# Query squares summed from two fp16 halves, and layer norms moved within VectorE's list, in a gated cross-attention layer with routed experts

### What does this kernel compute?

```python
def rmsnorm(x, g, eps=1e-5):
    var = jnp.mean(jnp.square(x), axis=-1, keepdims=True)
    return x * jax.lax.rsqrt(var + eps) * g
q = rmsnorm((hidden @ Wq).reshape(B, Sq, H, D), gq)
k = rmsnorm((enc @ Wk).reshape(B, Skv, H, D), gk)
v = (enc @ Wv).reshape(B, Skv, H, D)
attn = softmax(einsum('bqhd,bkhd->bhqk', q, k) / sqrt(D))
out = einsum('bhqk,bkhd->bqhd', attn, v).reshape(B, Sq, H * D) @ Wo
...
x = x + tanh(g_xattn) * xattn(layernorm(x), ctx)      # the function above
x = x + tanh(g_ffn) * ffn(layernorm(x))               # top-1 of 8 experts, and a shared one
```

### What was edited?

The sum of the query squares is made from two fp16 halves. ScalarE squares the query twice, scaled by 0.25 before the square: once into fp32, once into fp16. GpSimd subtracts the fp16 from the fp32 square and writes the rest as fp16. TensorE sums both halves in one accumulation, against a column of ones that is now fp16. The fp32 squares have one buffer instead of two, so ScalarE waits until GpSimd has read the head before. GpSimd's subtraction for head n+4 is the last step of its period n, and the squares that it needs come from ScalarE's period n+1.

On VectorE a new step Y stands between A and T3. It takes the statistics and norms of the next batch's tokens, and the layer norm of the feed-forward part, which before stood behind the last step of the list. The feed-forward part's statistics are now taken one batch after the tokens are finished (two tokens in period 14, aggregated in 15), not all in the last batch; the roots stand in period 5 of the last batch, and two tokens are normalised in each of its periods 6 to 12, where before four stood in each of periods 12 to 15.

```diff
-    DVE_STEPS = "T0 O D T1 {0} M0 L E T2 {1} F A T3 {2} M1 W {3} {4}"
+    DVE_STEPS = "T0 O D T1 {0} M0 L E T2 {1} F A Y T3 {2} M1 W {3} {4}"
...
-        one_col = sb("one_col", [P, 2], F32)
+        one_col = sb("one_col", [P, 4], F16)
-        q_sq = sb("q_sq", [P, 2, SQ], F32, att)
+        q_sq = sb("q_sq", [P, SQ], F32, att)
+        q_sq16 = sb("q_sq16", [P, 2, SQ], F16, att)
...
+            def query_squares(b, h):
+                n = b * H + h
+                pool.wait_ge(q_sq_s, n + 1)
+                pool.wait_ge(rq_ps, n + 2)
+                pool.wait_ge(q_sq_hi, n + 1)
+                pool.sem_inc(paced_pool, 1)
+                pool.tensor_tensor(q_sq16[:, 1, :], q_sq[:, :], q_sq16[:, 0, :], ALU.subtract).then_inc(q_sq_lo, 1)
...
+                if there(b, h, 4):
+                    query_squares(*at(b, h, 4))
...
                 pe.wait_ge(qp_lo_s, n + 1)
-                pe.sem_inc(paced_pe, 1)
+                pe.wait_ge(q_sq_lo, n + 1)
                 for t in range(QT):
-                    m = pe.matmul(SUM_PS[:, 2 * t + u:2 * t + u + 1], q_sq[:, u, t * P:(t + 1) * P], one_col[:, 0:1],
-                                  start=True, stop=True)
+                    sums, tokens = SUM_PS[:, 2 * t + u:2 * t + u + 1], slice(t * P, (t + 1) * P)
+                    pe.matmul(sums, q_sq16[:, 0, tokens], one_col[:, 0:1], start=True, stop=False)
+                    m = pe.matmul(sums, q_sq16[:, 1, tokens], one_col[:, 0:1], start=False, stop=True)
...
-                act.wait_ge(rq_ps, n + 1)
+                act.wait_ge(q_sq_lo, n)
+                act.wait_ge(rq_ps, n + 2)
                 act.wait_ge(qp_ps, n + 1)
                 act.wait_ge(q_ps, n + 1)
-                act.activation(q_sq[:, u, :], Q_BANK[:, 0:SQ], ACT.Square).then_inc(q_sq_s, 1)
+                act.activation(q_sq[:, :], Q_BANK[:, 0:SQ], ACT.Square, scale=Q_SCALE).then_inc(q_sq_s, 1)
+                act.activation(q_sq16[:, 0, :], Q_BANK[:, 0:SQ], ACT.Square, scale=Q_SCALE).then_inc(q_sq_hi, 1)
...
-                dve.tensor_scalar(rs3[:, 0, :], SUM_PS, D * EPS, None, ALU.add).then_inc(rq_mean, 1)
+                dve.tensor_scalar(rs3[:, 0, :], SUM_PS, 1.0 / Q_SCALE ** 2, D * EPS, ALU.mult, ALU.add).then_inc(rq_mean, 1)
...
+            NORM_ORDER = [*range(2, NT - QT), 0, 1]
-            def last_batch(h):
-                per = -(-(NT - QT) // 7)
-                if 4 <= h < 11:
-                    ln_stat(range(per * (h - 4), min(per * (h - 3), NT - QT)))
-                elif h == 11:
-                    ln_aggregate(range(NT - QT))
+            def finished_tokens(b, h):
+                done = range((b - 1) * QT, b * QT)
+                if h == (14 if b < B - 1 else 3):
+                    ln_stat(done)
+                if h == (15 if b < B - 1 else 4):
+                    ln_aggregate(done)
+                if b == B - 1 and h == 5:
                     dve.wait_ge(ln_aggr, NT - QT)
                     token_rsqrt(0, NT - QT)
-                elif 12 <= h < 16:
-                    for t in range(4 * (h - 12), min(4 * (h - 11), NT - QT)):
+                if b == B - 1 and 6 <= h < 14:
+                    for t in NORM_ORDER[2 * (h - 6):2 * (h - 5)]:
                         token_norm(t)
+            def between_scores(b, h):
+                if h == STATS_AT and prepares(b + 1):
+                    tokens_stats(b + 1)
+                if h == NORM_AT and prepares(b + 1):
+                    tokens_norm(b + 1)
+                if 1 <= b < B:
+                    finished_tokens(b, h)
...
+                    elif kind == "Y":
+                        between_scores(b, h)
...
-                if h == STATS_AT and prepares(b + 1):
-                    tokens_stats(b + 1)
-                if h == NORM_AT and prepares(b + 1):
-                    tokens_norm(b + 1)
-                if is_batch(b, B - 1):
-                    last_batch(h)
```

### Where does the old version spend its time?

How to read it: one execution, slowest core, us unless ns; L and a number is a source line. 1 busy time by engine, 2 the same in 40 slices (tenths; PEclk the granted TensorE clock), 3 DMA queues, 4 the chain that set the end, 5 groups by cost and what they waited for, 6 DMA issues and landing times.

```text
span 1973.1 us, 41323 instructions
## 1 busy us (share of the span) xinstructions
PE 1865.4 (95%) x13346; PEld 1301.9 (66%) x13346; DVE 1478.9 (75%) x3275; ACT 1356.3 (69%) x1970; POOL 1013.9 (51%) x1544
## 2 busy tenths in 40 slices
PE   6899999999999999999999999999999999788998
PEld 3456676666766676766766676666666777565565
DVE  4677877888778877887888788887888778855334
ACT  4677777777777777777777777777777777543332
POOL 3256664566465754675466646664566544413003
PEclk8999999999999999999999999999999999899999
DMA  5389999999999999999999999989998999967113
GB/s 188 115 197 224 229 193 223 220 235 197 231 198 236 199 234 203 227 225 202 222 225 231 203 222 221 235 192 214 221 231 177 214 240 235 200 134 302 46 57 97
DMA packets 929376, 399.29 MB, mean 202 GB/s; under 512 B 874753, under 2 KB 902545, under 8 KB 928017
## 3 DMA queue, kind: packets, MB, share of 16 engines
q1 hardware_dynamic: 918992, 364.18, 87.5%
q0 software_dynamic: 10176, 32.51, 5.2%
HBM read 153.30 MB, written 25.20 MB: 90 GB/s over the span
## 4 chain that ended last, share of the span: by engine, by line
PE 80%; DVE 7%; issue 4%; POOL 4%; ACT 3%; SPq 1%; DMA 1%; DVEq 0%; POOLq 0%; ACTq 0%
PE bank L352 17%; PE bank L353 16%; PE bank L354 16%; PE score_banks L352 9%; PE score_banks L354 8%; PE score_banks L353 8%; POOL pq_lo L678 3%; DVE sp L1455 3%; PE bank L903 1%; ACT pq_hi L1204 1%; SPq L509 1%; DVE ht_lo L1640 1%; PE bank L845 1%; DMA rk_bcast<-keys_inverse_norms 1%; PE bank L1040 1%
## 5 line engine op out<-in xcount | busy, mean ns | idle before, releaser
L1455 DVE CUSTOM_DVE_ANT_0 sp<-score_banks,rk_bcast 128x802 f32<-128x802 f32 (+1 forms) x512 | 507.0, 990 | 252.0 <-PE score_banks L354 232.4
L678 POOL TENSOR_TENSOR pq_lo<-sp,pq_hi 128x1601 f16<-128x1601 f32 x128 | 414.2, 3236 | 528.1 <-ACT pq_hi L1204 528.1
L352 PE MATMUL bank<-pt_hi,ctx_hi 128*128 128x256 f16 (+1 forms) x1664 | 454.6, 273 | 7.1 <-issue 7.1
L354 PE MATMUL bank<-pt_hi,ctx_lo 128*128 128x256 f16 (+1 forms) x1664 | 454.2, 273 | 0.0
L353 PE MATMUL bank<-pt_lo,ctx_hi 128*128 128x256 f16 (+1 forms) x1664 | 454.1, 273 | 0.0
L1197 ACT ACTIVATE sp<-sp,nbias,rq 128x1601 f32<-128x1601 f32 x256 | 439.6, 1717 | 17.7 <-DVE nbias L1465 16.3
L1147 ACT ACTIVATE k_sq<-bank 128x512 f32<-128x512 f32 (+1 forms) x416 | 248.0, 597 | 271.1 <-PE bank L354 249.1
L1204 ACT ACTIVATE pq_hi<-sp 128x1601 f16<-128x1601 f32 x256 | 393.4, 1537 | 50.6 <-DMA pt_lo<-pq_lo 47.6
L352 PE MATMUL score_banks<-ctxt_hi,qp_hi 128*128 128x401 f16 (+1 forms) x1024 | 343.1, 335 | 29.8 <-DVE mx L1455 29.7
L353 PE MATMUL score_banks<-ctxt_lo,qp_hi 128*128 128x401 f16 (+1 forms) x1024 | 341.9, 334 | 0.0
L354 PE MATMUL score_banks<-ctxt_hi,qp_lo 128*128 128x401 f16 (+1 forms) x1024 | 341.8, 334 | 0.0
(11 more groups left out here) (274 smaller groups left out, 3166.1 us busy)
## 6 DMA issues: line engine op xcount, KB each, us to landing
rk_bcast<-keys_inverse_norms SPq DMA_DIRECT2D x128, 800.5 KB, 5.6
split_weights<-w POOLq DMA_DIRECT2D x54, 256.0 KB, 5.4
w<-split_weights SPq DMA_DIRECT2D x8, 1536.0 KB, 17.4
w_f<-_L_ffn_gate_up_proj_dram POOLq DMA_DIRECT2D x32, 256.0 KB, 5.7
ctx_f<-in_ctx_dram SPq DMA_DIRECT2D x8, 768.0 KB
pt_hi<-pq_hi SPq DMA_TRANSPOSE x256, 5.7
pt_lo<-pq_lo SPq DMA_TRANSPOSE x256, 5.2
w_f<-in_L_ffn_down_proj_dram POOLq DMA_DIRECT2D x16, 256.0 KB, 5.8
```

The lines of the kernel that those rows point to most:

```text
L352: pe.matmul(ps, lhs[0], rhs[0], start=start, stop=False)
L354: return pe.matmul(ps, lhs[1], rhs[0], start=False, stop=stop)
L678: pool.tensor_tensor(pq_lo[0][:, 0:KV], SP[u][0][:, :], pq_hi[0][:, 0:KV], ALU.subtract).then_inc(s_lo0, 1)
L1455: dve.tensor_tensor_reduce(two(SP[u][q]), ps, two(RK[u]), 1.0, NEG, ALU.mult, ALU.max, mx2[:, q, j % 2:j % 2 + 1]).then_inc(s_scd, 1)
```

### How long did it take before?

| what | value |
|---|---|
| time, median of 3 runs | 1982.42 us (1978.89 to 1982.44) |
| the profiled execution: its own time, and its span | 1974.82 us, 1973.1 us |
| TensorE matmul busy | 1865.4 us, 95% |
| VectorE busy | 1478.9 us, 75% |
| ScalarE busy | 1356.3 us, 69% |
| GpSimd busy | 1013.9 us, 51% |
| chain that ended last, TensorE's share | 80% |
| granted TensorE clock, mean | 0.988 |

### Did it help?

Run time went up by 0.66%.

| | before | after |
|---|---|---|
| time, median | 1980.93 us (4 runs, 1978.89 to 1982.44) | 1993.16 us (4 runs, 1990.41 to 1996.02) |
| ratio after to before | | 1.0066, 95% interval 1.0040 to 1.0091 |
| profiled execution, its span | 1973.1 us | 1994.3 us |
| granted TensorE clock, mean | 0.988 | 0.980 |

The change made the kernel slower by 0.4 to 0.9%.

A forecast was written before the change was run, and what follows sets the result against it. It took TensorE to bound the kernel and summed -22 (passes) + 24 (waits) + 2 (second square) - 12 (layer norms) = -8 us, giving 1974 us, range 1953 to 1996; faster 0.50, same 0.17, slower 0.33.

The forecast's parts named there:

- The saving of the passes: Sums of query squares on TensorE: four fp16 passes take 0.20 us instead of 0.37, over 128 heads -22 us.
- the sum of the waits for the subtraction: TensorE waiting for GpSimd's late subtraction: some 4 us in each of seven batches, 28 us, partly swallowed, so +24 us.
- two kinds of period: TensorE waits some 2.6 us per batch behind the key norms' root chain, about 1.4 us more where GpSimd issues its DMA.
- The 4 us: Part of the 28 us of waits that TensorE's later waits for VectorE should swallow, leaving +24 us.
- The layer norms: Norms moved to mid-list on VectorE: -8 us in the last batch, -4 us from token norms of the other batches.
- The premise that TensorE bounds the kernel: Where the change acts, TensorE is busy 95% of the span and its queue rarely stands still in the eight batches.
- The second square on ScalarE: ScalarE squares once more per head but has idle time: +2 us.
- strongest way to slower: fp16 passes save only 6 us, GpSimd waits stay whole at 32 us, layer norms give 10 us: 1998 us; slower 0.33.

### Why was the prediction wrong?

It said 1974 us, faster by 8, with a range of 1953 to 1996; measured were 1993 us, slower by 12. The time lies inside the range, but the direction was wrong. The main cause is TensorE's wait, ahead of the sums of the query squares, for GpSimd's subtraction: 47.5 us in 32 waits, with a lower clock after the long ones, against 33 us that the fp16 passes save. With the layer norms in their old place, moving the subtraction ahead of GpSimd's long chains, and nothing else, took the kernel from 2011 us to 1972; with only the token norms of period 10 (the norms of the next batch's tokens) put back behind VectorE's last step, the same move took it from 2001 us to 1969. By the ratios to the kernel before, which ran beside each of them, these are 33 and 29 us.

In the changed kernel as it stands, taking the wait away does not show this: it took 1986 us with the subtraction left out and 2001 us with it moved ahead. The token norms in the middle of VectorE's list then cost about as much as the wait did, as the fourth point below tells.

- **The saving of the passes was put too low.** The prediction gave them 0.20 us per head; they take 0.11, and save 33 us where 22 were forecast. Matmuls of one column start 0.02 to 0.03 us apart. The Trainium skill's page "TensorE: Matmul & The Clock Gate", section "Wait — 56ns, not 53.3ns?", states that start-to-start never falls below about 25 ns however few the columns; this trace agrees, with a fresh weight load for each.
- **The step that failed: the sum of the waits for the subtraction, put at +24 us.** The prediction named two kinds of period rightly: 2.6 us forecast after the key norms and 2.9 measured, 1.4 forecast after the weight splitting and about 1.6 measured in most batches. It stopped there with 28 us, and took 4 off as swallowed by later waits. The trace has 47.5. The two kinds come to 33.3 us, as in one batch a wait after the weight splitting took 3.3. Three more periods, which the prediction did not count, add 14.2: periods 9 and 10, where another weight splitting and the token roots stand ahead of the subtraction, 12.1 us, and period 15 2.1. The subtraction was guessed at 0.6 us; its median is 0.68 and its mean 0.85. The 4 us were about right: with the sums changed and the norms in their old place, TensorE's waits for VectorE's score products fell from 29.7 to 26.3 us.
- **The clock was left out of the sum.** After each of the seven waits of about 3 us behind the key norms the granted clock was 0.50 to 0.68 over the next 4 us, and the periods behind them grew by 10.7 us. The mean granted clock was 0.988 before, 0.980 in the profiled run of the change (0.984 in its other three), and 0.988 and 0.989 in the two kernels with the subtraction ahead and the token norms last. For the same work TensorE was busy for 1849.8 us in the changed kernel and 1836.2 us in the one of these two that keeps the other norms in the middle: an estimate of 14 us for the clock.
- **The layer norms came out as forecast only in company.** In the changed kernel they are worth about 12 us: with the norms in their old place and the sums as changed the ratio to before was 1.0127, with both 1.0066 (the two intervals leave some 9 us of doubt on the difference). In the kernel before they are worth nothing (1983.9 us with the norms moved alone, ratio 1.0025), so that the forecast of 12 us came true is luck. In the middle of the list VectorE waits for GpSimd's token roots, and its norms run beside GpSimd's long low half of the probabilities: with the subtraction moved ahead the wait was 1.92 us, the two norms took 3.49 us, and TensorE then waited 3.87 us. In the changed kernel the wait was 0.93 us and the norms took 1.02, since the low half began later. That TensorE's own waits in periods 9 and 10 hold the low half back is a reading of the traces; no run tries it alone. So one fix without the other fails: the subtraction moved ahead with the token norms in the middle took 2001 us, the token norms moved back with the subtraction late also 2001, both together 1969.
- **The premise that TensorE bounds the kernel was half right.** With both costs removed, or with the subtraction left out altogether and the token norms last, 33 us less work on TensorE made 1969 and 1972 us, only some 10 us below the kernel before. The waits ahead of the attention output, for which the profile names no cause, grew from 7 to 30 us there; all of them end 0.2 to 0.3 us after a transposing DMA has landed. With the norms moved alone, where TensorE saves nothing, they were 25 us as well, so what lengthens them is not the saving itself and stays open.
- **The second square on ScalarE** was priced at 2 us. No run takes it away alone, so it stays open; the kernel without the subtraction and with the token norms last still has it and reached 1972 us.

The prediction's strongest way to slower ended at 1998 us, near the 1993 measured, but by luck: it had the passes save 6 us, where they save 33, and waits of 32 us, where there were 47.5 and a lower clock.

### What carries over to other kernels?

Before a producer on a path of the busiest engine is given to an engine with a list of its own, go through all periods of that list and note when it would reach the new step; the waits add up over the kinds of period, and here those of about 3 us brought TensorE's clock down as well. A step moved to the middle of a list brings its own waits there: ask what it waits for, and what runs beside it. When two such costs hide each other, undoing one shows nothing; the four combinations do.

### What did the runs show of the hardware?

- A VectorE norm of 128x256 (fp32, one tile in) takes 0.40 us, and up to 3.35 us where it meets the 3.2 us operation by which GpSimd makes the low half of the probabilities: begun 0.20 us after that operation, it ended 0.14 us after it. The Trainium skill's page "SBUF — State Buffer", section "Who interferes with whom", names such operations, a tile with scalars, among those that can take the port pair shared with GpSimd, whichever starts second being blocked until the first is done; these times agree.
- A wait of 2.9 us of a TensorE that was busy before and after it was enough for the granted clock to fall to 0.57 on the mean of the next 4 us. In the same trace it stayed at 1.00 after waits of 1.5 to 1.7 us at the same step.
- Weight loads of 128x128 fp16 that show 0.10 us each did not hold up one-column matmuls 0.02 to 0.03 us apart: four of them held TensorE for 0.11 us, while the four fp32 passes of the same sums held it for 0.37 us.
